# A decoder layer's second stage adds x1 in PSUM with an identity matmul, and every engine loop announces its closing branch

### What is the reference?

```python
# x (32, 256, 256), ctx_1024 (32, 77, 256)
x = _layernorm(x + attn(x, ...))                 # first stage: masked attention without softmax
x = _layernorm(x + xattn(ctx_1024, x))           # second stage: time warping, below
x = _layernorm(x + ffn(x, ...))                  # third stage: batch norm, product keys, top 8, gather, gelu

def _align_one(small, large):                    # small = ctx of one sequence (77, 256), large = x1 (256, 256)
    D = _pairwise_euclidean(small, large)
    R = _dtw_cost(D)
    i_idx, j_idx, valid = _backtrack(R, T_small, T_large)
    contrib = small[i_idx] * valid[:, None]
    return jnp.zeros((T_large, d)).at[j_idx].add(contrib)   # per column of x1, the sum of the context rows on its path
```

### What was edited?

In the second stage a second matmul with the identity adds x1 onto the warp product in the same PSUM bank, so the buffer y2, its VectorE sum and the semaphore for it are gone. VectorE's statistics and ScalarE's layernorm read PSUM directly. The warp banks are four instead of two (lanes by b modulo 4), so the TensorE and ScalarE loops of that stage have bodies of four sequences with eight peeled. TensorE itself waits for the x1 load, and the next load waits for the warp. And every engine loop of all three stages is made with `hint_back_edge=True`, which puts an instruction at the head of the body that announces the closing branch.

```diff
@@ -127,7 +127,6 @@
         ramp_ready = sem("ramp_ready")
         mask_ready = sem("mask_ready")
         warp_mm = sem("warp_mm")
-        sum2_done = sem("sum2_done")
         shift2_ready = sem("shift2_ready")
         var2_ready = sem("var2_ready")
         std2_ready = sem("std2_ready")
@@ -179,6 +178,10 @@
         bias = early.enter_context(nc.sbuf_tensor("bias", [2 * GAP + HS, 1], F32))
         proj = early.enter_context(nc.sbuf_tensor("proj", [P, C], F32))
 
+        def loop(eng, start, end):
+
+            return nc.Fori(start, end, engines=bass.OrderedEngineSet([eng.engine]), hint_back_edge=True)
+
         def rest(eng, spare):
 
             eng.sem_inc(spare, 1)
@@ -191,21 +194,21 @@
 
 
 
-            def step(i, par):
-                for stage, lag in stages:
+            def step(i, lane):
+                for stage, lag, *lanes in stages:
                     if lag is None:
                         stage()
                         continue
                     b = i - lag
                     if not isinstance(b, int) or 0 <= b < total:
-                        stage(b, (par + lag) % 2)
+                        stage(b, (lane - lag) % (lanes[0] if lanes else 2))
             for i in range(peel):
-                step(i, i % 2)
-            with eng.Fori(0, (total - peel) // unroll) as j:
+                step(i, i)
+            with loop(eng, 0, (total - peel) // unroll) as j:
                 for u in range(unroll):
-                    step(j * unroll + (peel + u), (peel + u) % 2)
-            for i in range(total, total + max(lag or 0 for _, lag in stages)):
-                step(i, i % 2)
+                    step(j * unroll + (peel + u), peel + u)
+            for i in range(total, total + max(lag or 0 for _, lag, *_ in stages)):
+                step(i, i)
 
         def dmas(b, par):
 
@@ -567,7 +570,6 @@
             ramp = sw("ramp", [S2, 2, T])
             mask = sw("mask", [S2, 2, T])
             x1_sb = sw("x1_again", [P, 2, NT, C])
-            y2 = sw("y2", [P, 2, NT, C])
             st2 = sw("st2", [P, 2, NT, 6])
             mv2 = sw("mv2", [P, 2, NT, 2])
             sd2 = sw("sd2", [P, 2, NT])
@@ -575,7 +577,7 @@
             nb2 = sw("nb2", [P, 2, NT])
             x2_sb = sw("x2_sb", [P, 2, NT, C])
             ps_bounds = bank[0][0:RP, 0:2 * NB].rearrange("p (a b) -> p a b", a=2)
-            ps_warp = [bank[1 + i][:, :].rearrange("p (t c) -> p t c", t=NT) for i in range(2)]
+            ps_warp = [bank[i][:, :].rearrange("p (t c) -> p t c", t=NT) for i in (1, 2, 5, 6)]
             ps_x2T = [bank[3 + i][:, :].rearrange("p (c t) -> p c t", c=CC) for i in range(2)]
             ps_key = [bank[4 + i] for i in range(4)]
             x1b = x1_d.rearrange("(b t p) c -> b p t c", b=NB, t=NT)
@@ -597,7 +599,7 @@
 
                 def load(b, par):
                     if later(b, 2):
-                        sp.wait_ge(sum2_done, b - 1)
+                        sp.wait_ge(warp_mm, b - 1)
                     sp.dma_start(x1_sb[:, par], one(x1b, b)).then_inc(x1_in[par], 16)
 
                 def store(b, par):
@@ -654,17 +656,18 @@
                     act.activation(sd2[:, par, :], mv2[:, par, :, 1], ACT.Sqrt, bias=eps_col[:, :])\
                         .then_inc(std2_ready, 1)
 
-                def norm(b, par):
+                def norm(b, lane):
+                    par = lane % 2
                     act.wait_ge(shift2_ready, b + 1)
                     if later(b, 2):
                         act.wait_ge(x2_out[par], dmas(b, par) - 16)
                         act.wait_ge(x2T_mm, b - 1)
                     for t in range(NT):
-                        last = act.activation(x2_sb[:, par, t, :], y2[:, par, t, :], ACT.Identity,
+                        last = act.activation(x2_sb[:, par, t, :], ps_warp[lane][:, t, :], ACT.Identity,
                                               scale=rs2[:, par, t:t + 1], bias=nb2[:, par, t:t + 1])
                     last.then_inc(x2_ready, 1)
 
-                pipeline(act, [(norm, 4), (ramps, 0), (std, 3)], 6)
+                pipeline(act, [(norm, 4, 4), (ramps, 0), (std, 3)], 8, unroll=4)
                 act.wait_ge(bnvar_ready, 1)
                 act.activation(bn_tmp[:, :], bn_mv[:, :, 1], ACT.Sqrt, bias=eps_col[:, :]).then_inc(bnstd_ready, 1)
 
@@ -682,15 +685,18 @@
                     mm = pe.matmul(ps_bounds[:, a, :], lo_hi[:, a, :], fold[:, :], start=True, stop=True)
                 mm.then_inc(bounds_mm, 1)
 
-                def warp(b, par):
-
+                def warp(b, lane):
+
+                    par = lane % 2
                     pe.wait_ge(mask_ready, b + 1)
-                    if later(b, 2):
-                        pe.wait_ge(sum2_done, b - 1)
+                    pe.wait_ge(x1_in[par], dmas(b, par))
+                    if later(b, 4):
+                        pe.wait_ge(x2_ready, b - 3)
                     for t in range(NT):
-                        mm = pe.matmul(ps_warp[par][:, t, :], mask[:, par, t * P:(t + 1) * P],
-                                       ctx_rows[:, bass.ds(b, 1), :].rearrange("s a c -> s (a c)"),
-                                       start=True, stop=True)
+                        pe.matmul(ps_warp[lane][:, t, :], mask[:, par, t * P:(t + 1) * P],
+                                  ctx_rows[:, bass.ds(b, 1), :].rearrange("s a c -> s (a c)"),
+                                  start=True, stop=False)
+                        mm = pe.matmul(ps_warp[lane][:, t, :], ident[:, :], x1_sb[:, par, t, :], start=False, stop=True)
                     mm.then_inc(warp_mm, 1)
 
                 def turn(b, par):
@@ -703,7 +709,7 @@
                                               x2_sb[:, par, t, c * P:(c + 1) * P], ident[:, :])
                     mm.then_inc(x2T_mm, 1)
                 pe.wait_ge(keymap_done, 1)
-                pipeline(pe, [(turn, 4), (warp, 1)], 6)
+                pipeline(pe, [(turn, 4), (warp, 1, 4)], 8, unroll=4)
 
             @block.vector
             def _(dve):
@@ -727,7 +733,7 @@
                     U = 10
                     looped = rows // U * U if rows >= 2 * U else 0
                     if looped:
-                        with dve.Fori(0, looped // U) as i:
+                        with loop(dve, 0, looped // U) as i:
                             w, t = i * (U * W), i * (U * T)
                             for u in range(U):
                                 row(w + u * W, t + u * T)
@@ -772,7 +778,7 @@
                     U = 10
                     looped = rows // U * U if rows >= 2 * U else 0
                     if looped:
-                        with dve.Fori(0, looped // U) as j:
+                        with loop(dve, 0, looped // U) as j:
                             r, t = j * -U, j * (-U * T)
                             for u in range(U):
                                 climb(q, r + (rows - 1 - u), t + (rows - 1 - u) * T, u % 2)
@@ -795,16 +801,10 @@
                                              scalar=bounds[0:S2, 1, bass.ds(b, 1)], in1=ramp[:, par, :],
                                              op0=ALU.is_le, op1=ALU.min).then_inc(mask_ready, 1)
 
-                def add(b, par):
+                def stats(b, lane):
                     dve.wait_ge(warp_mm, b + 1)
-                    dve.wait_ge(x1_in[par], dmas(b, par))
-                    if later(b, 2):
-                        dve.wait_ge(x2_ready, b - 1)
-                    dve.tensor_tensor(y2[:, par], ps_warp[par], x1_sb[:, par], ALU.add).then_inc(sum2_done, 1)
-
-                def stats(b, par):
                     for t in range(NT):
-                        dve.bn_stats(out=st2[:, par, t, :], in_=y2[:, par, t, :])
+                        dve.bn_stats(out=st2[:, lane % 2, t, :], in_=ps_warp[lane][:, t, :])
 
                 def aggr(b, par):
                     for t in range(NT):
@@ -830,8 +830,8 @@
 
                 def settle():
                     dve.drain()
-                pipeline(dve, [(add, 2), (recip, 3), (settle, None), (masks, 0), (shift, 3), (chan_stats, 5),
-                               (stats, 2), (settle, None), (aggr, 2)], 8, unroll=4)
+                pipeline(dve, [(recip, 3), (settle, None), (masks, 0), (shift, 3), (chan_stats, 5),
+                               (stats, 2, 4), (settle, None), (aggr, 2)], 8, unroll=4)
                 dve.drain()
                 for c in range(CC):
                     last = dve.bn_aggr(out=bn_mv[:, c, :], in_=bn[:, c, :, :].rearrange("p b s -> p (b s)"))
@@ -903,7 +903,7 @@
 
                 for g in range(2):
                     step(g, g)
-                with eng.Fori(1, GROUPS // 2 - 1) as j:
+                with loop(eng, 1, GROUPS // 2 - 1) as j:
                     for par in range(2):
                         step(2 * j + par, par)
                 for g in range(GROUPS - 2, GROUPS):

```

### What does the profiler show before the change?

The page is one execution under the profiler, slowest core; times in us unless marked ns, Lnnn a source line. Parts: engine busy times, 40 slices in busy tenths (PEclk is TensorE's granted clock), DMA queues, the critical chain, the costliest instruction groups (busy, mean ns, idle before and its releaser), DMA issues. The chain is left out here.

```text
span 3178.1 us, 81270 instructions
## 1 busy us (share of the span) xinstructions
PE 2833.5 (89%) x30692; PEld 2261.9 (71%) x30692; DVE 2746.7 (86%) x8246; ACT 737.8 (23%) x1302; POOL 602.2 (19%) x604
## 2 busy tenths in 40 slices
PE   7960067699999999999999999999999999999997
PEld 5850045477778787878787878787877787878776
DVE  5667877799989999989999999999898999999974
ACT  4720034222212222222221222222222222222210
POOL 1320000122212122212222222212222222222221
PEclk9975556899999999999999999999999999999998
DMA  5550036000000000000000000000000000000000
GB/s 171 175 145 0 0 109 204 19 2 12 12 12 12 12 12 12 12 12 12 12 12 12 12 12 12 12 12 12 12 12 12 12 12 12 12 12 12 8 8 8
DMA packets 88596, 94.14 MB, mean 30 GB/s; under 512 B 6109, under 2 KB 86910, under 8 KB 88062
## 3 DMA queue, kind: packets, MB, share of 16 engines
q1 hardware_dynamic: 88206, 88.74, 9.1%
HBM read 60.94 MB, written 27.79 MB: 28 GB/s over the span
## 5 line engine op out<-in xcount | busy, mean ns | idle before, releaser
L970 POOL TENSOR_TENSOR hot_lo<-hot_lo,valsT 128x512 f32<-128x512 f32 x512 | 538.6, 1052 | 2398.0 <-DVE hot_lo L1227 2398.0
L1020 PE MATMUL bank<-x2T,dnT 128*64 128x256 f32 x8192 | 985.3, 382 | 0.4 <-ACT gelh L1122 0.4
L1043 PE MATMUL bank<-up,gelh 128*128 128x256 f32 x4096 | 896.1, 380 | 2.8 <-DVE gelh L1238 2.8
L1043 PEld LDWEIGHTS bank<-up,gelh 128*128 128x128 f32 x4096 | 779.3, 190 | 135.2 <-issue 28.7
L1225 DVE TENSOR_TENSOR hot_hi<-iota,valsT 128x1024 f32<-128x1024 f32 x512 | 825.8, 1613 | 15.9 <-ACT valsT L1117 15.9
L1020 PEld LDWEIGHTS bank<-x2T,dnT 128*64 128x64 f32 x8192 | 601.6, 138 | 192.7 <-issue 12.8
L1033 PEld LDWEIGHTS bank<-hot_lo,hot_hi 128*64 128x64 f32 x16384 | 587.3, 140 | 127.8 <-issue 74.7
L1033 PE MATMUL bank<-hot_lo,hot_hi 128*64 128x64 f32 x16384 | 584.0, 224 | 62.2 <-DVE gelh L1238 26.4
L1122 ACT ACTIVATE gelh<-bank 128x512 f32<-128x512 f32 x512 | 305.8, 598 | 813.3 <-PE bank L1020 812.6
L1238 DVE TENSOR_TENSOR gelh<-bank,gelh 128x512 f32<-128x512 f32 x512 | 348.6, 681 | 80.8 <-PE bank L1033 53.0
L1227 DVE TENSOR_TENSOR hot_lo<-offs,valsT 128x512 f32<-128x512 f32 x512 | 352.3, 688 | 0.0
(11 more groups left out here) (145 smaller groups left out, 1958.1 us busy)
## 6 DMA issues: line engine op xcount, KB each, us to landing
x_scratch<-x_sb SPq DMA_DIRECT2D x64, 256.0 KB, 2.2
xT_sb<-in_xT SPq DMA_DIRECT2D x32, 256.0 KB, 2.8
x_sb<-in_x SPq DMA_DIRECT2D x32, 256.0 KB, 2.8
x_again<-x_scratch SPq DMA_DIRECT2D x32, 256.0 KB, 2.7
x_tile<-x_scratch SPq DMA_DIRECT2D x32, 256.0 KB, 3.0
x_res<-x_scratch SPq DMA_DIRECT2D x32, 256.0 KB, 3.2
out_y<-yo SPq DMA_DIRECT2D x32, 256.0 KB, 2.4
gelh<-in_table SPq DMA_DIRECT2D x4, 1024.0 KB, 8.9
```

What stands on the lines that cost most here:

```text
L970: pool.tensor_tensor(hot_lo[:, slot(q)], hot_lo[:, slot(q)], valsT[:, par, 2, TQ * q:TQ * (q + 1), None].to_broadcast([P, TQ, 2 * CL]), AL ...
L1020: mm = pe.matmul(ps_h[q % 2][rows, c, :], dnT[:, k, 2 * q + c, rows], x2T[:, k, :, :].rearrange("p a t -> p (a t)"), start=(k == 0), stop= ...
L1043: mm = pe.matmul(ps_out[:, a, :], gelh[:, par, c, a, :], up[:, c, :], start=(c == 0), stop=(c == CL - 1))
```

### How long did it take before?

| what | value |
| --- | --- |
| median of 3 runs | 3185.77 us (3181.36 to 3189.07) |
| the profiled execution | 3179.85 us, span 3178.1 us |
| TensorE matmul busy | 2833.5 us, 89% |
| VectorE busy | 2746.7 us, 86% |
| ScalarE busy | 737.8 us, 23% |
| GpSimd busy | 602.2 us, 19% |
| mean granted TensorE clock | 0.934 |

### Faster or slower?

Run time went down by 1.7%.

The changed kernel takes 3132.22 us (median of 4 runs, 3131.07 to 3134.53) against 3186.39 us (3181.36 to 3189.07): 54.2 us less, ratio 0.9833, interval 0.9816 to 0.985. The forecast was 3140 us. The profiled execution after took 3132.27 us, its span 3130.5 us; the mean granted clock rose from 0.934 to 0.950.

A forecast was written before the change was run, and what follows sets the result against it. The prediction took TensorE to limit the third stage, with 13 stalls between turns, and VectorE to pace the second stage's pipeline. Its terms gave 3186 - 32 - 12 - 2 = 3140 us, 3118 to 3172 us with 8 chances in 10.

The forecast's parts named there:

- the 13 gaps: Third stage, between the loop's turns: TensorE stands still 13 times, 35.7 us in all, 2.7 us each.
- the fetch of the body's head: Third stage: all 13 gaps read as TensorE fetching the head of a long body after its closing branch.
- The size of the stalls: Third stage: TensorE's 13 standstills between turns read as 23.2 + 12.5 = 35.7 us.
- 32 us: Third stage: the amount taken off 3186 us for TensorE's stalls at the loop's turns.
- VectorE without its sum of 0.69 us: Second stage's pipeline: VectorE sets the pace at 3.34 us a sequence and would need about 2.65 us without the sum.
- the 12 us: Second stage: the amount taken off 3186 us for VectorE losing its sum.
- the six short turns of the path search: Loops of the cost table and the climb: their six short turns give perhaps 2 us.
- The sum, 3140 us: Whole kernel: 3186 - 32 - 12 - 2 = 3140 us.

### Why was the prediction right, and where its steps were wrong?

**The main cause.** The gain of 54.2 us is first of all the end of a stall: TensorE stood still for its own instructions at each of the 13 turns of its third-stage loop. In the profiled execution before, the 13 groups that hold a turn take 42.9 us more than the others; after the change they take nothing more. With the announcement put on TensorE's third-stage loop alone the kernel took 3143.07 us, and with the whole change 3132.22 us, against 3186 to 3189 us before.

**That the 13 gaps came from TensorE's own closing branch** was right, against the chain of waits, which puts 8 of 13 down to GpSimd: that product ended by chance when the stall did (at 940.82 us, and the matmul started at 940.85 us). The announcement on TensorE's loop alone took the cost of the turns from 42.9 to 7.1 us.

**The forecast read the gap as the fetch of the body's head. That step was wrong.** The head's fetch keeps the sequencer for 3.45 us (median), but TensorE still has matmuls queued: they last until 0.4 us after the sequencer is back. The gap is the fetch of the block behind it, which is asked for only when the head's has arrived, and can be used about 3.1 us after that. In the kernel before, the first weight load of the body is the last instruction of its block, so nearly nothing covers those 3.1 us, and TensorE stands still for 2.7. The announcement isn't even needed: with no loop announced and 16 idle instructions ahead of the loop, in a stretch where TensorE waits anyway, the kernel took 3143.7 us; and 80 idle instructions that moved the loop of another version back to the bad place brought the stall back. Behind the unannounced branch the next instruction of the sequencer came after 3.5 us on TensorE (a body of 3780 instructions), after 2.8 us on VectorE (622), and after 0.24 us on ScalarE (143). TensorE's fetches are of 16 KB; those that start 1.0 to 1.3 us after VectorE's branch are of 8 KB. For TensorE, with its queued work, the dear part was the block after the target's: 2.7 us of stall, against 3.5 us of the branch that its queued matmuls covered.

**The place of the loop is a second, silent part of the change.** Without any announcement the identity matmul brought the kernel to 3151.1 us, because its longer code moved the loop by 176 instructions, to a place where the target's block holds 80 instructions more and the turns cost 17.2 us. With 80 idle instructions that moved it back to the bad place the same kernel took 3180.4 us. So in the measured change the two overlap: the announcements give 3151.1 - 3132.2 = 19 us, the moved code about 30 us (29 by the times, 33 by the ratios to the kernel before beside each), and each alone would have given most of the sum, as announcing all loops without the identity matmul did (3142.5 us).

**The size of the stalls** was read as 35.7 us, and the 3140 us take off 32 us for them. No run shows the 32 us: 42.9 us went with the whole change, and 42.9 - 7.1 = 35.8 us with the announcement on TensorE's loop alone. The waits count only TensorE's idle time, 2.7 us a turn; the turns cost 3.3 us. After four of the 13 the granted clock falls from 1.00 to 0.50 for 3.4 us (a mean of 0.83 over the 10 us behind the stall, against 1.00 after the nine others): those four turns cost 4.1 to 5.0 us, the nine 2.4 to 3.2 us. Kernels with the long stall also scatter from run to run (3176.7 to 3204.3 us for the kernel before), and those without it hardly do (3131.1 to 3134.5 us for the changed one). VectorE's unannounced turn costs something too: with TensorE's announced and no other, 7.1 us are left, and 1.7 us when all others were announced and TensorE's loop had no stall. Of the others it is VectorE whose sequencer stands still at the turn, for 2.8 us unannounced and 0.5 us announced; GpSimd's and ScalarE's go on after 0.2 to 0.3 us either way.

**The clock rose in the second stage.** TensorE works without a gap from 421.54 us until the clock rises from 0.50 to 1.00 at about 425 us; two of the 128x256 matmuls with the identity take 1.06 us before and 0.60 us after it. The granted clock stays at 1.00 with 85% busy (33.82 of 40 us), nearly the share at which it had stayed at 0.50 before (33.78), although TensorE then has gaps again (1.05 us at 428.12 us), as VectorE sets the pace. Without that rise the change would have been slower there, by an estimate: at 0.50 the first sequence's two products took 425.08 - 421.54 = 3.54 us, and the transposes take 1.11 us, 4.65 us in place of 3.34. No other level than 0.50 and 1.00 is in the clock records of the eleven traces.

**That VectorE without its sum of 0.69 us would need 2.65 us a sequence** was wrong: 3.08 us. The term missed is a wait that the sum had covered. VectorE's statistics go to ScalarE for the square root and come back for the reciprocal; the sum stood between, and now VectorE waits 0.36 us for the root in each sequence, 12.2 us in all (0.4 us in all before). 3.34 - 0.69 + 0.36 = 3.01, and 3.08 was measured. The tie of the x1 load to TensorE was no limit: with four buffers the wait for the load was gone and the period 3.09 us. So no run shows the 12 us that the 3140 us take off for the second stage: it gave 5.7 us. Announcing all loops with and without the identity matmul, the third stage starts at 528.06 and at 533.09 us: the matmul's own worth is 5.0 us there. Of the 9.8 us between these two profiled executions another 3.7 us come from a granted clock below 1.00 in the last two long products of the kernel without it: 29.4 and 30.1 us in place of 27.9 each.

**That the six short turns of the path search would give 2 us** was wrong in sign. Their gaps of 0.6 to 0.8 us stayed, and each of the four kernels with these loops announced has one stall of 2.7 us in the instructions behind the last of the cost table's loops, so the pipeline starts 1.9 us later.

The sum, 3140 us, came out 8 us high: 11 us too little for the turns, 6 us too much for the second stage, 4 us too much for the short loops, and 6.5 us by which the profiled execution before (3179.85 us) lies under the median (3186.4 us); that it lost less in its turns than the median run is likely but not shown.

**What stays open.** The kernel with all loops announced but TensorE's third-stage one has its head, by the compiled stream, at the same number as the kernel with two idle instructions, and yet no stall. Its fetches look as in the kernel with 16 idle instructions: the third block is asked for 10.0 us after the first branch, against 9.5 us there and 8.1 us in the kernel before, and its page counts 257 fetches, as with 16 idle instructions, and not 269, as before. So its head lies behind the boundary, as if the two announcements in TensorE's earlier loops took more room in the loaded stream than one instruction each; that wasn't shown. In the changed kernel, with the branch announced, the next block is asked for at 4.95 us, later than in the kernels with a stall (4.0 to 4.7 us), and TensorE doesn't stand still; how the announced loop has its instructions by then wasn't shown. That the other engines' announcements aren't needed for it is shown by the run with 16 idle instructions, which reached 3143.7 us without any. The stretch behind the last full group differs by up to 5 us between kernels without stalls. 2.2 to 2.4 us of that is the granted clock: the last 128 matmuls take 27.9 us where it has risen before they start and 30.1 to 30.3 us where it rises behind their start. Why it rises early in one kernel and late in another wasn't shown, nor what makes up the rest.

### What carries over to other kernels?

The long hardware loop on the busy engine paid here at each turn for two fetches of instructions, one after the other (begun 1.02 and 4.26 us after the first branch). Announce the closing branch of such a loop, or, where that can't be done, see that the body's head lies at the start of a block of 256 instructions and not at its end: the turns cost 42.9 us with the head at the end, 7.7 us with it at the start and 7.1 us announced. When a change alters the length of the code ahead of such a loop, time a version with the loop moved by idle instructions before believing that the change did it: here 16 idle instructions were worth as much as the announcements. And before an operation is taken off an engine, look for the round trip to another engine that it covers; its worth is its duration less that wait (0.69 - 0.36 us here).

### What did the runs show of the hardware that I had not expected?

The cost of the 13 turns is of the profiled execution, which in the kernel before took 3179.85 us, and with the identity matmul and 80 idle instructions 3194.23 us, the longest of its ten. The places are counted in the compiled stream; the block ends behind number 244.

| kernel | first weight load of the body, modulo 256 | announced: TensorE, VectorE | 13 turns, us | median, us |
| --- | --- | --- | --- | --- |
| before | 244 | no, no | 42.9 | 3186.4 |
| 2 idle instructions | 246 | no, no | 57.0 | 3196.2 |
| identity matmul | 164 | no, no | 17.2 | 3151.1 |
| identity matmul, 80 idle | 244 | no, no | 56.0 | 3180.4 |
| 16 idle instructions | 4 | no, no | 7.7 | 3143.7 |
| TensorE's loop announced | 245 | yes, no | 7.1 | 3143.1 |
| the same, 255 idle | 244 | yes, no | 7.2 | 3144.3 |
| all announced but TensorE's | 246 | no, yes | 1.7 | 3144.3 |
| all announced | 247 | yes, yes | 0 | 3142.5 |
| the change | 167 | yes, yes | 0 | 3132.2 |

The same program with its loop moved by 14 instructions (2 idle ones against 16) differs by 52 us, 1.6%. A turn with a stall of 2.7 us (mean) cost 4.1 to 5.0 us where the granted clock fell to 0.50 after it, and 2.4 to 3.2 us where it stayed at 1.00. VectorE's branch is recorded with 63 ns, although its sequencer goes on only 2.8 us later: read the start of the next instruction, and not the branch alone. And a chain of waits names for a stall whatever ended at its end: the move of the stall into the middle of a product, where no semaphore is waited for, told more than the engine that was named.
